# A recommendation tower on one core: spreads shared by count over three engines, the last eight samples merged straight into place, layers in pieces

**Profiler page.** The page is one execution under the profiler, slowest core; times in us unless marked ns, Lnnn a source line. Parts: engine busy times, 40 slices in busy tenths (PEclk is TensorE's granted clock), DMA queues, the critical chain, the costliest instruction groups (busy, mean ns, idle before and its releaser), DMA issues.

```text
span 102.0 us, 3316 instructions
## 1 busy us (share of the span) xinstructions
PE 93.8 (92%) x1375; PEld 76.6 (75%) x1375; DVE 70.7 (69%) x196; ACT 60.8 (60%) x122; POOL 67.5 (66%) x73
## 2 busy tenths in 40 slices
PE   5999899999999969999989999999998799987891
PEld 2256568887888668888859998999967789767780
DVE  5689999999999999999107999950249012299210
ACT  3397974967959298426460493950539623499542
POOL 6477787777777887787777777777777777700000
PEclk9999999999999999999999999999999999999999
DMA  2899848678688774847865222122221222210000
GB/s 27 285 306 334 314 72 341 177 241 307 144 356 250 214 309 122 185 89 198 265 215 142 58 58 53 51 58 51 56 53 51 56 53 61 51 32 0 6 6 1
DMA packets 6619, 14.40 MB, mean 141 GB/s; under 512 B 1942, under 2 KB 2070, under 8 KB 6589
## 3 DMA queue, kind: packets, MB, share of 16 engines
q1 hardware_dynamic: 4410, 9.73, 27.6%
q0 software_dynamic: 2048, 4.20, 18.2%
q10 hardware_dynamic: 146, 0.27, 0.7%
HBM read 14.18 MB, written 0.00 MB: 139 GB/s over the span
## 4 chain that ended last, share of the span: by engine, by line
POOL 55%; issue 18%; DMA 10%; PE 10%; DVE 3%; ACT 2%; ACTq 0%
POOL gathered L342 55%; DMA gathered<-in_table,row_ids 10%; PE p L585 4%; PE p_t L542 2%; DVE emb L354 1%; ACT z L248 1%; PE p_z L566 1%; PE p_t L601 1%; PE p L601 1%; ACT h L481 1%; ACT emb L462 0%; PE p L609 0%; PE p_t L609 0%; DVE mask L357 0%; DVE blank L348 0%
## 5 line engine op out<-in xcount | busy, mean ns | idle before, releaser
L342 POOL DMA_INDIRECT gathered<-in_table,row_ids x64 | 65.4, 1022 | 20.5 <-issue 18.3
L374 DVE TENSOR_SCALAR mask<-hot_shifted 128x512 fp32r<-128x512 f32 x86 | 31.9, 433 | 1.3 <-ACT hot_shifted L438 1.3
L526 PE MATMUL p<-mask,high 128*128 128x512 f32 x86 | 27.6, 401 | 0.0
L532 PE MATMUL p<-mask,low 128*128 128x512 f32 x86 | 27.0, 395 | 0.4 <-DVE low L383 0.4
L532 PEld LDWEIGHTS p<-mask,low 128*128 128x128 f32 x86 | 15.8, 188 | 4.6 <-DVE low L383 1.5
L526 PEld LDWEIGHTS p<-mask,high 128*128 128x128 f32 x86 | 15.6, 188 | 3.7 <-ACT high L449 0.5
L585 PE MATMUL p<-z,w_sb 128*64 128x64 f32 (+1 forms) x224 | 15.6, 246 | 2.2 <-DVE z L248 1.2
L585 PEld LDWEIGHTS p<-z,w_sb 128*64 128x64 f32 (+1 forms) x224 | 14.9, 161 | 2.7 <-DVE z L248 1.3
L449 ACT CAST high<-tab 128x512 fp32r<-128x512 f32 (+1 forms) x20 | 12.1, 651 | 6.2 <-DMA tab<-in_hot_table 5.3
L454 ACT COPY emb<-p 128x512 f32<-128x512 f32 (+1 forms) x10 | 10.6, 1058 | 7.2 <-PE p L532 7.1
L383 DVE TENSOR_TENSOR low<-tab,high 128x512 fp32r<-128x512 f32 (+1 forms) x20 | 14.4, 718 | 0.0
(11 more groups left out here) (45 smaller groups left out, 73.6 us busy)
## 6 DMA issues: line engine op xcount, KB each, us to landing
tab<-in_hot_table SPq DMA_DIRECT2D x5, 512.0 KB, 3.9
hot_raw<-in_hot_ids SPq DMA_DIRECT2D x8, 256.0 KB, 4.7
tab<-in_hot_table SPq DMA_DIRECT2D x3, 640.0 KB, 4.5
w_sb<-in_w SPq DMA_DIRECT2D x6, 256.0 KB
gathered<-in_table,row_ids POOLq DMA_INDIRECT x64, 3.7
tab<-in_hot_table SPq DMA_DIRECT2D x3, 256.0 KB, 4.5
tab<-in_hot_table ACTq DMA_DIRECT2D x1, 256.0 KB, 4.3
x_sb<-in_x_t SPq DMA_DIRECT2D x1, 256.0 KB, 3.3
```

The costliest lines, as they stand in the source:

```text
L342: nc.gpsimd.indirect_dma_start(gathered[:, g % G_RING, :], None, table, bass.IndirectOffsetOnAxis(row_ids[:, g:g + 1], 0)).then_inc(gather ...
L374: nc.vector.tensor_scalar(mask[:, m % MASK_RING, :], hot_shifted[:, e % TABLE_RING, :], float(-c), None, ALU.is_equal).then_inc(mask_ready, 1)
L526: nc.tensor.matmul(p_1[:, e % 2, :], high[:, e % TABLE_RING, c * D:(c + 1) * D], mask[:, m % MASK_RING, :], start=(c == 0), stop=False)
L532: nc.tensor.matmul(p_1[:, e % 2, :], low[:, e % TABLE_RING, c * D:(c + 1) * D], mask[:, m % MASK_RING, :], start=False, stop=(c == HC[e] - ...
```

**Old kernel.**

| | before |
|---|---|
| time, median of 3 | 103.45 us |
| profiled execution, its own time | 103.76 us |
| its span | 102.0 us |
| TensorE matmul busy | 93.8 us (92%) |
| VectorE busy | 70.7 us (69%) |
| ScalarE busy | 60.8 us (60%) |
| GpSimd busy | 67.5 us (66%) |

**Task.**

```python
e = stack([tbl_f[ids[:, f]] for f in range(26)], axis=1)      # 512 x 26 x 128
combined = concatenate([e, r_dense_x[:, None, :]], axis=1)    # 512 x 27 x 128
interact = einsum('bfd,bgd->bfg', combined, combined)
z = interact[:, TRIU_I, TRIU_J]                               # 351 pairs
h = concatenate([z, r_dense_x], axis=1)                       # 479
h = maximum(h @ W_top1 + b_top1, 0)                           # 512
h = maximum(h @ W_top2 + b_top2, 0)                           # 256
y = h @ W_top3
```

**Modification.** The 16 spreads of a block are dealt out by count, `SHARES`: nine to VectorE and seven to ScalarE, in the last block seven, five and four to GpSimd. Each share is issued in two parts. GpSimd first waits for all gathers. The last step (gather 63, the last eight samples) is computed with other matmuls, four for each sample, whose outputs lie in the partitions of `z`; its two merges, both predicated, write `z` itself, and the last block's spreads cover 56 samples and wait only for the step before. Two small constant masks are loaded for it. Layers 1 and 2 become separate jobs for each 128 output columns (four and two pieces), which the scheduler can put other work between. The scheduler's times, its search and `FIRST_BY` change too, so that the order of jobs differs elsewhere.

```diff
-PAIRED = range(0,8)
+PAIRED = range(0, 8)
+DIRECT = range(STEPS-1,STEPS)
...
+SHARES = [(9, 7, 0), (9, 7, 0), (9, 7, 0), (9, 7, 0), (7, 5, 4)]
...
+def parts(n, engine):
+
+    first = sum(SHARES[n][:engine])
+    end = first + SHARES[n][engine]
+    middle = (first + end + 1) // 2
+    return [range(first, middle), range(middle, end)] if end - first > 1 else [range(first, end)] if end > first else []
...
+DIRECT_FROM = step_samples(DIRECT.start)[0] if DIRECT else B
...
-        def copy_to_z(copy, n, s, signal):
+        def copy_to_z(copy, n, copies, signal):
 
-            first, end = BLOCK_AT[n] // GROUP, BLOCK_AT[n + 1] // GROUP
...
+            first, end = BLOCK_AT[n] // GROUP, min(BLOCK_AT[n + 1], DIRECT_FROM) // GROUP
+            for i in copies:
+                s, j = divmod(i, 4)
...
+            for k in range(STEPS):
+                pool.wait_ge(gather_in[k], 16 * len(step_gathers(k)))
+            for n in range(BLOCKS):
+                for copies in parts(n, 2):
+                    pool.wait_ge(second_merged, steps_for(min(BLOCK_AT[n + 1], DIRECT_FROM)))
+                    copy_to_z(nc.gpsimd.tensor_copy, n, copies, z_copied_pool)
...
+            def merge_direct(k):
+
+                if k == DIRECT.start:
+                    dve.wait_ge(dense_in, 16 * N_DENSE)
+                first, end = step_samples(k)
+                dve.wait_ge(inter_done, k + 1)
+                nc.vector.copy_predicated(direct_z(k), first_direct[:, 0:end - first, :], direct_columns(k, 0)).then_inc(first_copied, 1)
+                dve.wait_ge(first_copied, k + 1)
+                nc.vector.copy_predicated(direct_z(k), second_direct[:, 0:end - first, :], direct_columns(k, 1)).then_inc(second_merged, 1)
...
-                    dve.wait_ge(second_merged, steps_for(BLOCK_AT[i[0] + 1]))
-                    copy_to_z(nc.vector.tensor_copy, i[0], i[1], z_low_copied)
+                    dve.wait_ge(second_merged, steps_for(min(BLOCK_AT[i[0] + 1], DIRECT_FROM)))
+                    copy_to_z(nc.vector.tensor_copy, i[0], parts(i[0], 0)[i[1]], z_copied_dve)
...
-                if k in PAIRED:
+                if k in DIRECT:
+                    first, end = step_samples(k)
+                    for n in range(first, end):
+                        for j in range(4):
+                            from_slot = 0 if j == 0 else CQ
+                            slots = emb[:, n, from_slot:from_slot + 2 * MERGED].rearrange("p (h q) -> p h q", h=2)
+                            slots = slots[:, :, j * CQ - from_slot:(j + 1) * CQ - from_slot]
+                            last = nc.tensor.matmul(p_z[PAD * j:PAD * j + PAD, k % Z_RING, (n - first) * 2 * CQ:(n - first + 1) * 2 * CQ],
+                                                    emb[:, n, :], slots, start=True, stop=True)
...
+            def layer1(n, c):
+
+                if c == 0:
+                    pe.wait_ge(z_copied_dve, parts_until(n, 0))
+                    pe.wait_ge(z_copied_act, parts_until(n, 1))
+                    if parts(n, 2):
+                        pe.wait_ge(z_copied_pool, parts_until(n, 2))
+                    if BLOCK_AT[n + 1] > DIRECT_FROM:
+                        pe.wait_ge(second_merged, STEPS)
...
+                for t in range(CQ):
+                    for i in range(0, P, rows):
+                        last = nc.tensor.matmul(l1_columns(n, c)[i:i + rows], w1_sb[:, t, c * P + i:c * P + i + rows],
+                                                z[:, t, BLOCK_AT[n]:BLOCK_AT[n + 1]], start=(t == 0), stop=(t == CQ - 1))
+                if c == C1 - 1:
+                    last.then_inc(l1_done, 1)
...
+            def layer2(n, m):
...
+                if m == C2 - 1:
+                    last.then_inc(l2_done, 1)
...
-FIRST_BY = {('layer3', 1): -12, ('y_out', 2): 6, ('spread_act', 3, 2): 9, ('interact', 13): -5, ('interact', 10): 6, ('spread_act', 3, 3): 3, ('interact', 4): 9}
+FIRST_BY = {('t_copy', 10): 5, ('layer2', 0, 0): -4, ('layer2', 0, 1): -4, ('transpose', 16): -9, ('layer1', 2, 2): 9, ('layer1_low', 3): 6, ('layer2', 3, 0): 11, ('merge', 8): 10, ('interact', 9): 11, ('spread', 2, 1): 4, ('spread_act', 2, 1): 8, ('layer1', 2, 3): -3}
```

More of the change, by code:

```diff
@@ L97, in steps_for, with parts_until @@
     return next(k + 1 for k in range(STEPS) if step_samples(k)[1] >= samples)
+PER_DIRECT = max((step_samples(k)[1] - step_samples(k)[0] for k in DIRECT), default=0)
+def parts(n, engine):
[3 more added lines that the diff above has]
+    return [range(first, middle), range(middle, end)] if end - first > 1 else [range(first, end)] if end > first else []
+def parts_until(n, engine):
+    return sum(len(parts(i, engine)) for i in range(n + 1))
+DIRECT_FROM = step_samples(DIRECT.start)[0] if DIRECT else B
 def block_samples(n):
@@ L118, in columns, with tower @@
     return min(CQ, MERGED - j * CQ)
-def tower(nc, table, gather_ids, hot_tables, hot_ids, x_t, x_rows, second, w1, w2, b2, w3, out):
+def tower(nc, table, gather_ids, hot_tables, hot_ids, x_t, x_rows, second, direct, w1, w2, b2, w3, out):
     with ExitStack() as ctx:
@@ L154, in tower @@
         merged = sb("merged", [P, B // GROUP - len(PAIRED_GROUPS), MERGED], F32)
+        first_direct = sb("first_direct", [P, PER_DIRECT, CQ], I32)
+        second_direct = sb("second_direct", [P, PER_DIRECT, CQ], I32)
         second_sb = sb("second_sb", [P, GROUPS_MAX, PAIR, HALF], I32)
@@ L203, in tower @@
         second_merged = sem("second_merged")
-        z_low_copied = sem("z_low_copied")
-        z_high_copied = sem("z_high_copied")
+        z_copied_dve = sem("z_copied_dve")
+        z_copied_act = sem("z_copied_act")
+        z_copied_pool = sem("z_copied_pool")
         l1_done = sem("l1_done")
@@ L213, in tower @@
         out_done = sem("out_done")
-        N_DENSE = 5 + len(W1_AT) + len(W2_AT) + 2
+        N_DENSE = 7 + len(W1_AT) + len(W2_AT) + 2
         def step_columns(k, first, end):
@@ L222, in step_columns, with direct_columns, direct_z @@
             return p_z[:, k % Z_RING, 0:count * SLOTS].rearrange("p (g c) -> p g c", g=count)[:, :, first:end]
+        def direct_columns(k, h):
+            first, end = step_samples(k)
+            both = p_z[:, k % Z_RING, 0:(end - first) * 2 * CQ].rearrange("p (n h t) -> p n h t", h=2, t=CQ)
+            return both[:, :, h, :]
+        def direct_z(k):
+            first, end = step_samples(k)
+            return z[:, :, first:end].rearrange("p t n -> p n t")
         def step_merged(k, end):
@@ L236, in step_second @@
             return second_sb[:, 0:len(step_groups(k)), 0]
-        def copy_to_z(copy, n, s, signal):
-            first, end = BLOCK_AT[n] // GROUP, BLOCK_AT[n + 1] // GROUP
[L241 to L245, removed]
+        def copy_to_z(copy, n, copies, signal):
+            first, end = BLOCK_AT[n] // GROUP, min(BLOCK_AT[n + 1], DIRECT_FROM) // GROUP
+            for i in copies:
+                s, j = divmod(i, 4)
+                if first in PAIRED_GROUPS:
+                    source = merged_pairs[32 * s:32 * s + SLOTS, first - PAIRED_GROUPS.start:end - PAIRED_GROUPS.start, s % PAIR]
+                else:
+                    source = merged[32 * s:32 * s + SLOTS, single_group(first):single_group(first) + end - first]
                 dst = z[32 * j:32 * j + SLOTS, 0:columns(j), first * GROUP:end * GROUP]
@@ L310, in _ @@
             sp.dma_start(second_sb[:], second).then_inc(second_in, 16)
+            sp.dma_start(first_direct[:], direct[:, 0]).then_inc(dense_in, 16)
+            sp.dma_start(second_direct[:], direct[:, 1]).then_inc(dense_in, 16)
             for j in range(4):
@@ L412, in _ @@
                         dve.wait_ge(second_in, 16)
-                    merge(*i)
+                    if i[0] in DIRECT:
+                        merge_direct(*i)
+                    else:
+                        merge(*i)
                 if what == "spread":
-                    dve.wait_ge(second_merged, steps_for(BLOCK_AT[i[0] + 1]))
-                    copy_to_z(nc.vector.tensor_copy, i[0], i[1], z_low_copied)
+                    dve.wait_ge(second_merged, steps_for(min(BLOCK_AT[i[0] + 1], DIRECT_FROM)))
+                    copy_to_z(nc.vector.tensor_copy, i[0], parts(i[0], 0)[i[1]], z_copied_dve)
                 if what == "layer1_low":
@@ L504, in _ @@
                 if what == "spread_act":
-                    act.wait_ge(second_merged, steps_for(BLOCK_AT[i[0] + 1]))
-                    copy_to_z(nc.scalar.copy, i[0], i[1], z_high_copied)
+                    act.wait_ge(second_merged, steps_for(min(BLOCK_AT[i[0] + 1], DIRECT_FROM)))
+                    copy_to_z(nc.scalar.copy, i[0], parts(i[0], 1)[i[1]], z_copied_act)
                 if what == "layer1_high":
@@ L554, in interact @@
                 pe.wait_ge(t_copied, k + 1)
-                if k in PAIRED:
+                if k in DIRECT:
+                    first, end = step_samples(k)
+                    for n in range(first, end):
```

(87 more changed lines are left out.)

**Forecast.** GpSimd's gathers bound the kernel until about 88.8 us; the last block's layer 1 starts at 93.4 to 94.0 instead of 95.14, then 6.9 us less about 0.2. Gain 1.3 to 1.9 at best, taken as 1.4: 102.05 us, range 101.3 to 103.0.

**After the run.** About level: a run takes 0.45% more time than it did.

The changed kernel takes 103.89 us (median of 7 runs, 103.52 to 103.93), the kernel before 103.41 us (7 runs beside them, 103.0 to 103.7): the ratio is 1.0045, with a 95% interval of 1.003 to 1.0061. It is slower by about half a microsecond; forecast was a gain of 1.4.

The account below looks back on a forecast made before the run.

Parts of the forecast that it names:

- GpSimd's gathers set the pace until 88.8 us: GpSimd, until about 88.8 us: gathers issued back to back at 1.25 us each, the last from 87.90, untouched by the change.
- The last eight samples can be used from 90.7 to 91.1: Last gather: landing about 3.2 us after its issue begins, so its samples are not usable before roughly 90.7 to 91.1.
- The 3.2 us that the forecast took for a landing: End of the gathers: time from the beginning of a gather's issue to its landing, about 3.2 us by the rows.
- Pieces let the fourth block's layer 1 begin two or more microseconds sooner, before the last gathers are in: TensorE: layers in pieces let step 13's transposes in; fourth block's layer 1, at 92.59 before, begins two or more microseconds sooner.
- The last spread is released at about 91.4: Last block: landed at 89.9, transpose 0.3, copy 0.3, interaction 0.35, merges 0.45, so spreads need only the step before, about 91.4.
- Then 2.0 us on VectorE: Last block, after the spreads' release: VectorE's seven copies of 0.22 us and two small merges, 2.0 us.
- GpSimd's copies might be slow enough to hold layer 1 back: Last block: GpSimd's four copies at a microsecond or more each hold layer 1 until 95.7, time 104.0 us; slower 0.07.
- The merging of the last samples straight into place is a gain: Last block: its 16 copies waited for the very last merge, at 92.59; now the last spread needs only the step before.
- The rest, 6.9 us, stays, less about 0.2: The stretch from the start of the last block's layer 1 on: 6.9 us as before, less about 0.2.
- a start of 95.14 us: Last block's layer 1 in the kernel before: starts at 95.14, forecast to move to 93.4 to 94.0.

**Why the prediction was wrong.**

The forecast was a gain of 1.4 us, to 102.05 us (range 101.3 to 103.0); measured were 103.89 against 103.41 us for the kernel before, a loss of 0.45% (0.3 to 0.6%). The **main cause** of the outcome is the order on TensorE: pieces of the fourth block's layer 1 were queued in front of the last steps' transposes and interactions, so the copies that bring the last block to layer 1 (its spreads) were released at 92.30 us, no sooner than the last merge of the old kernel (92.28 for the same step, 92.59 for the last). With only those pieces moved to where TensorE waits anyway (the better order, below), the release came at 91.18, the last block's layer 1 began at 94.55 instead of 95.23, and the kernel took 103.29 us, a ratio of 0.9983 (0.9955 to 1.0011) to the kernel before. That undoes the loss; it does not bring the gain.

Step by step:

- *GpSimd's gathers set the pace until 88.8 us.* Right: issues stay 1.25 us apart and the last begins at 87.78, before 87.90 and, in a second trace, 87.46.
- *The last eight samples can be used from 90.7 to 91.1.* Wrong, and both ways. In the kernel before the last gather took 2.5 us from issue to landing, in the changed one 4.2, and with the better order 3.7, where TensorE idled 0.93 us for it. In the changed kernel a 16 KB load of TensorE's instructions lies in the burst of the last gather, and 4 KB of the gather come a microsecond behind the rest. The first fence is the changed kernel's stretches (last columns: granted clock, DMA share, GB/s), the second its DMA queues from 89.2 to 89.9 us (packets, MB, share of the DMA engines), the third those from 90.7 to 91.5, the fourth those of the kernel before from 89.9 to 91.5:

```profile
89.30:89.80 0.50, 0.50 (x22) 0.50 (x22) 0.19 (x1) 0.48 (x2) 0.00 (x0) 1.00 0.58 156
...
90.70:90.90 0.20, 0.20 (x34) 0.16 (x20) 0.00 (x0) 0.17 (x1) 0.00 (x0) 1.00 0.14 20
```

```profile
q0 software_dynamic: 29, 0.06, 28.5%
q8 instruction: 1, 0.02, 13.3%
```

```profile
q0 software_dynamic: 2, 0.00, 3.6%
```

```profile
q8 instruction: 1, 0.02, 4.9%
q0 software_dynamic: 7, 0.00, 0.2%
```

  In the kernel before the load follows the gather's data. 20 GB/s over 0.2 us is the 4 KB. The old kernel shows the same delay at other gathers, with no edit at all. The 3.2 us that the forecast took for a landing is the first row below, the gather issued at 85.40, which had a load in its burst; in the second trace of the same kernel that gather, issued at 84.96, had none and landed after 2.5 us:

```profile
85.40 3.23 DMA gathered<-in_table,row_ids
```

```profile
DMA to landing us min/median/max: 2.5/2.5/2.5
```

  In these two traces 45 gathers are issued after 60 us. Of 37 the last 4 KB piece was in by 2.24 us after the issue. Of the other eight it was in after 2.47 to 3.38 us; each had a load running during its burst, and a piece that started within 0.06 us of that load's end. With 101 more wait instructions in TensorE's stream of the old kernel, a load fell into the burst of the gather before the last, and that one landed after 3.3 us, the last after 2.5. So GpSimd's new waits for the gathers are not needed for the delay, and the load accounts for it; no run moved the load in the changed kernel itself. In the change as it stood TensorE idled 0.2 us for the late landing, and VectorE was still at its copies when the last interaction was done; with the better order the idle time was 0.9 us.

- *Pieces let the fourth block's layer 1 begin two or more microseconds sooner, before the last gathers are in.* Right in itself (89.15 for 92.59) and of no use: nothing at the end waited for that layer's output, and its pieces held up what did matter. This is the step that failed. It counted TensorE's idle time as room, and did not ask in whose place the early work would stand.
- *The last spread is released at about 91.4.* 92.30; it is 91.18 with the better order.
- *Then 2.0 us on VectorE.* It was 2.57: copies of 0.27 us beside GpSimd's, not 0.22, and two direct merges of 0.30, not 0.2. Then came 0.33 us to the layer's first weight load, where before 0.07 had passed after ScalarE's last copy; the sum had nothing for it. From the release of the spreads to the first matmul it was 2.9 us, so the term was too small by 0.9.
- *GpSimd's copies might be slow enough to hold layer 1 back.* They took 0.31 us each. With GpSimd's share given to the others the time was 103.72 us, a ratio of 1.0035 (1.0017 to 1.0054): the share neither costs nor brings anything that can be measured.
- The merging of the last samples straight into place is a gain: without it the last layer 1 started 0.6 us later, and the kernel took 104.45 us in the one run of four at full clock, 105.79 to 106.07 in those where the clock fell.
- *The rest, 6.9 us, stays, less about 0.2.* It stayed, 6.87 us; the 0.2 did not come off.

The forecast also took its gain off a start of 95.14 us, read in an execution of 103.76 us, 0.3 above the median; in another, of 103.0 us, the old kernel took 0.32 us less from the last gather's issue to that layer. So up to 0.3 us of the gain may not have been there to be had.

What adds up to a loss and not to nothing is not settled to the tenth: from the last gather's issue to the last layer 1 the changed kernel took 7.45 us, two traces of the old one 7.24 and 6.92.

Nor was TensorE's clock in the forecast. With all four pieces behind the last interaction the traced execution had TensorE busy for 2.62 us of 4, then granted 0.50, and the fourth block's layer 1 took 3.18 in place of 2.09 us. The median was 104.52 us: 105.30 to 106.26 in the four runs of ten with the lower clock, 103.51 to 104.62 in the six without. So the early pieces, for which nothing waits, also filled a stretch in which the clock could fall, but that order was slower at full clock too, as the whole layer then stood behind the last interaction. The Trainium skill (TensorE: Matmul & The Clock Gate, What's actually happening) says that a gate sets the clock by how busy the engine has been; the rows agree, with 0.50 after stretches with idle time in the traces of three of the runs (the pieces put last, no direct way, the added waits) and 1.00 in the change.

**What to carry to other kernels.**

When work is cut into pieces so that it can start sooner, ask for each place in the in-order queue what stands behind it, and put the pieces only where the engine waits for someone else: here that alone was 0.6 us (103.29 for 103.89). An engine's idle time before the end is a gain only if what ends the wait can itself come sooner. When a change alters an engine's instruction count, compare where its instruction loads fall, and look at the granted clock in every run before the durations are compared.

**What the runs showed of the hardware.**

- TensorE can stand for its own instructions. It stopped for 0.32 us after 61 of 64 matmuls of one interaction (the run with all pieces put last), and for 1.57 us after 22 of 32 of another (the run with 101 wait instructions added), with no wait between them. Both stops stand at the same place in TensorE's stream, behind 2,497 instructions of the trace, though they are in different kernels and at different work. They ended 2.4 and 2.7 us after a 16 KB load of the instruction queue had begun. These loads lie 3.4 to 7.5 us apart from 60 us on in the traces of the two kernels; there are 11 in each, for some 2,820 to 2,920 TensorE instructions. The Trainium skill (Runtime: NRT & Kernel Launch, Instruction fetch mechanics) says that instructions stream in 16 KiB blocks of 256 while the block before runs, and that a block's boundary is mostly hidden. The trace agrees nearly on the count, with 257 to 266 instructions for each load; at the two stops the boundary was not hidden, at 0.32 and 1.57 us.
- A gather's landing stretched from 2.5 to 2.6 us up to 3.2 to 4.2 where such a load lay in its burst, and a 4 KB piece of the gather came in only when the load's packet had ended.
- After 2.1 us of idle, in the run without the direct way, the granted clock fell from 1.00 to 0.50, and layer 1 of 64 samples took 3.50 in place of 2.08 us. Of four executions of that kernel one kept its clock, so the same order of work can go either way.
- From a predicated copy into `z` of 128x32 elements to the first weight load that waited for it 0.33 us passed in the changed kernel and 0.18 us with GpSimd's share given back; from ScalarE's copies it was 0.07 us in both traces of the kernel before. No run tells why.
